# Decay exponents from constant triangles, ahead of the scores, and a depthwise convolution one step later

## What was changed

Three things change. The exponents come from a constant f16 triangle (on the stationary side) times a masked f16 copy of the decays, which is held as a high and a low part; they are written to banks 6 and 7 at the start of a step, before the inputs of the recurrence. GpSimd now makes four masked f16 tiles for a step rather than two in f32. The block convolution's accumulators move from those banks to SBUF; it runs a step later, in three portions between VectorE's operations of the recurrence, and the scores, the two halves of the pointwise sum and lin1 are put in another order on TensorE. The last scaling of a step's recurrence output, `carried_part`, is done at the start of the next step. Not shown: the f16 copies of the masks and the decays in the setup of a batch, where four operations are added, and the decays are now kept at or above -60000; `inputs`, `sources`, `pointwise` and `products` are split into the parts that the new order calls; a few waits follow the moved tiles.

```diff
@@ -240,6 +245,7 @@
         o1 = [wk([P, ROWS + 2, WP]) for k in range(2)]
         acc = [wk([P, T]) for k in range(2)]
         acc_odd = wk([P, T])
+        chain = [wk([P, T]) for k in range(2)]
         act1 = [wk([P, T]) for k in range(2)]
         s_sb = [wk([P, T // 2])[0:DS + NS, :] for k in range(2)]
...
@@ -261,7 +267,7 @@
         xdt = wk([P, M, 2, DI])
         Bw = wk([P, M, 2, DS])
         pr = [arena[:, at[0] + k * 2 * P:at[0] + (k + 1) * 2 * P].rearrange("p (a b) -> p a b", b=P) for k in range(6)]
-        am = [wk([P, M, P]) for d in "fb"]
+        am = [[wk([P, M, P], F16) for part in "hl"] for d in "fb"]
         Lm = [wk([P, M, P]) for d in "fb"]
         Mm = [wk([P, M, P]) for d in "fb"]
...
@@ -663,10 +670,14 @@
                 pool.tensor_copy(pd[g.slot][DS:P, :], dec[DS:P, bass.ds(g.i * -M + (NT - 1) * M, M)]).then_inc(pp_done, 1)
                 pool.wait_ge(pp_done, g.count(4))
+                pool.sem_inc(passed, 1)
+
+            def spread(g):
                 pool.wait_ge(d_done, g.back(1).count(2))
-                for d, mask in enumerate((gt, lt)):
-                    pool.tensor_tensor(am[d][:], mask[:].unsqueeze(1).to_broadcast([P, M, P]),
-                                       pp[g.slot][:, 3, :, d].unsqueeze(2).to_broadcast([P, M, P]), ALU.mult).then_inc(am_done, 1)
+                for d, (mask, first) in enumerate(((le_h, g.i * M), (ge_h, g.i * -M + (NT - 1) * M))):
+                    for part in range(2):
+                        pool.tensor_tensor(am[d][part], mask[:].unsqueeze(1).to_broadcast([P, M, P]),
+                                           par_h[d][:, part, bass.ds(first, M)].unsqueeze(2).to_broadcast([P, M, P]), ALU.mult).then_inc(am_done, 1)
             def gated(g):
                 pool.wait_ge(t1_done, g.count())
...
@@ -690,14 +701,17 @@
                 g = g and g.on(0)
                 if g and known(g) == 0:
                     params(g)
+                    spread(g)
+                if z:
+                    gated(z)
                 if n:
                     correct(n)
+                if g and known(g) != NT - 1:
+                    params(g.back(-1))
                 if z:
                     normed(z)
-                if g:
-                    gated(g)
                 if g and known(g) != NT - 1:
-                    params(g.back(-1))
+                    spread(g.back(-1))
             run(pool, step)
...
@@ -761,7 +775,7 @@
                     act.wait_ge(halo_done, u.count(2))
                     act.wait_ge(dw_chain, u.back(1).count(8))
                     for j in range(2):
-                        act.activation(chain_bank[j][:].rearrange("p (r w) -> p r w", w=W), block_source(u, j), ACT.Copy,
+                        act.activation(chain[j].rearrange("p (r w) -> p r w", w=W), block_source(u, j), ACT.Copy,
                                        scale=dww[:, j:j + 1]).then_inc(begun, 1)
             def smooth(t):
...
             def decays(g):
                 act.wait_ge(m_done, g.back(1).count(2))
                 for d in range(2):
                     act.wait_ge(d_done, g.count(2, d + 1))
-                    act.activation(Lm[d][:].rearrange("p m t -> p (m t)"), pb[2 + d][:], ACT.Exp).then_inc(l_done, 1)
+                    act.activation(Lm[d][:].rearrange("p m t -> p (m t)"), ex_bank[d][:], ACT.Exp).then_inc(l_done, 1)
             def squares(g):
                 act.wait_ge(yz_done, g.count())
...
@@ -810,21 +826,20 @@
             def step(t, g):
                 z = g and g.on(1)
                 g = g and g.on(0)
-                if t:
-                    take_lin(t)
                 if g:
-                    inputs(g)
+                    decays(g)
+                    inputs(g, 0)
                 if z:
                     squares(z)
                 if g:
-                    decays(g)
+                    inputs(g, 1)
                 if t:
                     smooth(t)
+                    take_lin(t)
                 if z:
                     take_y(z)
                 if t:
                     late(t)
-                if t:
                     begin_block_conv(t)
             def after(b):
...
@@ -948,23 +963,26 @@
                     dve.tensor_copy(o1[u.slot][:, ROWS + 1, :], o1[other][:, 1, :]).then_inc(halo_done, 1)
                     dve.tensor_copy(o1[other][:, 0, :], o1[u.slot][:, ROWS, :]).then_inc(halo_done, 1)
-            def block_conv(t):
-                u = t.on(3)
+            def block_conv(t, j0, j1):
+                u = t.on(4)
                 if not u:
                     return
-                dve.wait_ge(silu_done, u.back(2).count())
-
-                rows = lambda x: x[:].rearrange("p (r w) -> p r w", w=W)
-                for j in range(2, 9):
-                    bank_j = rows(chain_bank[j % 2])
+                if j0 == 2:
+                    dve.wait_ge(silu_done, u.back(2).count())
+
+                rows = lambda x: x.rearrange("p (r w) -> p r w", w=W)
+                for j in range(j0, min(j1, 9)):
+                    sum_j = rows(chain[j % 2])
                     if j < 4:
                         dve.wait_ge(begun, u.count(2, j - 1))
                     else:
                         dve.wait_ge(dw_chain, u.count(8, j - 3))
-                    dve.scalar_tensor_tensor(rows(acc_odd) if j == 7 else bank_j, block_source(u, j), dww[:, j:j + 1], bank_j,
+                    dve.scalar_tensor_tensor(rows(acc_odd) if j == 7 else sum_j, block_source(u, j), dww[:, j:j + 1], sum_j,
                                              ALU.mult, ALU.add).then_inc(dw_chain, 1)
+                if j1 < 10:
+                    return
                 dve.wait_ge(dw_chain, u.count(8, 7))
-                dve.tensor_tensor(acc[u.slot][:], acc_odd[:], chain_bank[0][:], ALU.add).then_inc(dw_chain, 1)
+                dve.tensor_tensor(acc[u.slot], acc_odd, chain[0], ALU.add).then_inc(dw_chain, 1)
             def pre(b):
                 cnt = [0]
...
@@ -1069,20 +1095,29 @@
                 z = g and g.on(1)
                 g = g and g.on(0)
                 tail = g and not t
+                if z:
+                    carried_part(z)
+                if t:
+                    block_conv(t, 2, 7)
                 if g:
                     value(g)
-                if t:
-                    take_conv(t)
                 if tail:
                     past(g, 0, 1)
-                if g:
-                    sources(g)
                 if z:
                     norm(z)
+                if g:
+                    scaled_x(g)
+                if t:
+                    block_conv(t, 7, 8)
+                if g:
+                    scaled_b(g)
                 if tail:
                     past(g, 1, 2)
                 if g:
                     mixes(g)
+                if t:
+                    block_conv(t, 8, 10)
+                    take_conv(t)
                 if tail:
                     past(g, 2, 4)
                 if g:
...
@@ -1095,8 +1130,6 @@
                     sums(g)
                 if tail:
                     past(g, 6, B - 1)
-                if t:
-                    block_conv(t)
             run(dve, step, pre)
...
@@ -1242,7 +1277,7 @@
                     pe.wait_ge(s_done, t.at(5).count())
                     pe.wait_ge(o1_done, t.at(3).count())
                     if g:
-                        pe.wait_ge(m_done, g.back(1).count(2))
+                        pe.wait_ge(m_done, g.count(2))
                     mm(misc_bank[:], lin1[:], x1[u.slot][:], start=True, stop=True).then_inc(lin_done, 1)
...
@@ -1296,24 +1330,28 @@
                         if m == M - 1:
                             ins.then_inc(g_done, 1)
-            def exponents(g):
+            def exponents(g, tail):
+                pe.wait_ge(l_done, g.back(1).count(2))
+                if tail and known(g) != 0:
+                    pe.wait_ge(st3_done, g.v * (2 * (B - 1)) + ((g.c - 1) * (B - 1) + 6))
+                for d, (mask, neg) in enumerate(((gt_h, neg_f), (lt_h, neg_b))):
+                    pe.wait_ge(am_done, g.count(4, 2 * d + 2))
+                    mm(ex_bank[d][:], ident_h[:], neg[:].rearrange("p m t -> p (m t)"), start=True, stop=False)
+                    mm(ex_bank[d][:], mask[:], am[d][0].rearrange("p m t -> p (m t)"), start=False, stop=False)
+                    mm(ex_bank[d][:], mask[:], am[d][1].rearrange("p m t -> p (m t)"), start=False, stop=True).then_inc(d_done, 1)
+
+            def chunk_states(g):
                 pe.wait_ge(xv_done, g.count())
                 pe.wait_ge(z_done, g.count())
-                for d, (mask, neg) in enumerate(((le, neg_f), (ge, neg_b))):
-                    pe.wait_ge(am_done, g.count(2, d + 1))
-                    mm(pb[2 + d][:], ident_h[:], neg[:].rearrange("p m t -> p (m t)"), start=True, stop=False, skip_group_check=True)
-                    for m in range(M):
```

(90 more changed lines are left out.)

## The program it belongs to

```python
o = einsum('bihw,io->bohw', x, lin1_w) + lin1_b          # pointwise
o = silu(depthwise_conv_3x3(o, dw_w) + dw_b)
s = einsum('bcl,cd->bld', o.reshape(b, c, h * w), fc_in_w)
y1 = mamba2(s, ...)                                      # forward in l
y2 = flip(mamba2(flip(s, 1), ...), 1)                    # backward in l
o = batch_norm(((y1 + y2) @ fc_out_w).T.reshape(b, c, h, w))
return sigmoid(einsum('bihw,io->bohw', o, conv4_w) + conv4_b) * x + x

def mamba2(u):                       # l = 16384, state 64 x 64, one head
    z, xBC, dt = split(u @ W_in)
    xs, Bm, Cm = split(silu(causal_conv4(xBC)))
    dt = softplus(dt + dt_bias); dA = exp(-dt * exp(A_log))
    h[t] = dA[t] * h[t-1] + outer(dt[t] * xs[t], Bm[t])
    y = (h[t] @ Cm[t] + D * xs) * silu(z)
    return (y * rsqrt(mean(y * y) + 1e-5) * norm_w) @ W_out
```

## The kernel as it stood

| What | Value |
|---|---|
| Median of 3 runs | 8149.92 us (8143.98 to 8153.1) |
| Profiled execution, its own time | 8148.63 us |
| Span of the profile | 8146.9 us |
| TensorE (PE) busy | 6818.6 us, 84% |
| VectorE (DVE) busy | 4703.4 us, 58% |
| ScalarE (ACT) busy | 3547.3 us, 44% |
| GpSimd (POOL) busy | 2190.7 us, 27% |
| HBM traffic | 177 GB/s over the span |

### Its profile

One profiled execution on the slowest core, in us unless ns is written; L12 is line 12 of the kernel. 1 busy time (PEld: TensorE's weight loads), 2 busy tenths in 40 slices (PEclk: granted clock), 3 DMA queues, 4 the chain that ended last, 5 costly groups with the idle time before them and its releaser, 6 DMA issues.

```text
span 8146.9 us, 204026 instructions
## 1 busy us (share of the span) xinstructions
PE 6818.6 (84%) x70276; PEld 4115.6 (51%) x70276; DVE 4703.4 (58%) x9532; ACT 3547.3 (44%) x5265; POOL 2190.7 (27%) x3611
## 2 busy tenths in 40 slices
PE   6777777777678997997997997998899799799766
PEld 2333333333335664664664665665666466466322
DVE  3333333333375775775775776677677577666533
ACT  2333333333234554554554554555455455333355
POOL 0000000000003443443443443443344344244100
PEclk8888888888898998998998998999999899899888
DMA  7888998888863443443443443443444344344699
GB/s 198 225 226 227 228 227 225 226 228 227 226 217 118 147 147 105 148 148 103 148 147 102 149 147 113 142 147 121 132 147 143 109 147 148 116 142 142 238 426 406
DMA packets 854351, 1447.52 MB, mean 178 GB/s; under 512 B 89764, under 2 KB 504068, under 8 KB 811908
## 3 DMA queue, kind: packets, MB, share of 16 engines
q1 hardware_dynamic: 854020, 1443.68, 59.4%
HBM read 885.54 MB, written 557.85 MB: 177 GB/s over the span
## 4 chain that ended last, share of the span: by engine, by line
PE 47%; DVE 9%; issue 7%; DMA 5%; ACT 3%; DVEq 1%; SPq 0%; POOL 0%; ACTq 0%; POOLq 0%
PE bank L1269 6%; PE bank L1276 6%; PE bank L1306 6%; DVE arena L1043 5%; PE bank L1295 3%; DMA result<-arena 3%; PE bank L1328 3%; PE bank L1235 3%; PE bank L1229 2%; PE bank L1246 2%; PE bank L1230 2%; PE bank L1231 2%; PE bank L1233 2%; ACT arena L798 2%; PE bank L1304 2%
## 5 line engine op out<-in xcount | busy, mean ns | idle before, releaser
L1179 PE MATMUL bank<-arena 32*128 32x512 f16 x15360 | 1057.9, 431 | 565.4 <-DVE arena L911 544.1
L964 DVE SCALAR_TENSOR_TENSOR bank<-arena,dww,bank 128x512 f32<-128x512 f32 x1536 | 1058.1, 750 | 134.0 <-ACT bank L764 134.0
L1179 PEld LDWEIGHTS bank<-arena 32*128 32x128 f16 x15360 | 426.3, 103 | 1191.4 <-issue 909.8
L754 ACT ACTIVATE arena<-bank,lin1b 128x512 f32<-128x512 f32 x256 | 176.6, 690 | 1391.2 <-DVE arena L967 1314.3
L682 POOL TENSOR_TENSOR rs<-ssq,minus_half 128x8 f32<-128x8 f32 x256 | 422.2, 1649 | 1240.5 <-DVE ssq L1066 1240.5
L911 DVE TENSOR_SCALAR arena<-bank 128x512 f32<-128x512 f32 x512 | 329.1, 685 | 644.2 <-PE bank L1179 638.8
L674 POOL TENSOR_TENSOR arena<-arena 128x512 f32<-128x512 f32 x256 | 325.9, 1273 | 1216.2 <-DVE arena L1052 1216.2
L731 ACT ACTIVATE arena<-bank 128x512 f32<-128x512 f32 x512 | 275.6, 589 | 828.9 <-PE bank L1179 824.8
L935 DVE SCALAR_TENSOR_TENSOR arena<-bank,cbias,arena 128x512 f32<-128x512 f32 x256 | 192.1, 750 | 728.3 <-PE bank L1236 689.6
L1043 DVE SCALAR_TENSOR_TENSOR arena<-arena,bank 64x64 f32<-64x64 f32 x2048 | 570.6, 279 | 60.2
L1276 PEld LDWEIGHTS bank<-wtok,arena 128*128 128x128 f32 x4096 | 480.4, 193 | 216.6 <-issue 216.6
(11 more groups left out here) (189 smaller groups left out, 13563.4 us busy)
## 6 DMA issues: line engine op xcount, KB each, us to landing
stack_spill<-arena SPq DMA_DIRECT2D x256, 1024.0 KB, 8.7
arena<-stack_spill SPq DMA_DIRECT2D x257, 512.0 KB, 4.1
arena<-s_spill SPq DMA_DIRECT2D x512, 256.0 KB
arena<-stack_spill SPq DMA_DIRECT2D x514, 192.0 KB, 2.6
arena<-y_spill SPq DMA_DIRECT2D x72, 1024.0 KB, 9.7
arena<-in_traw SPq DMA_DIRECT2D x128, 560.0 KB, 5.3
arena<-center_spill SPq DMA_DIRECT2D x257, 256.0 KB, 4.2
arena<-in_x SPq DMA_DIRECT2D x257, 256.0 KB, 4.6
```

The lines of the kernel that those rows point to most:

```text
L964: dve.scalar_tensor_tensor(rows(acc_odd) if j == 7 else bank_j, block_source(u, j), dww[:, j:j + 1], bank_j, ALU.mult, ALU.add).then_inc(d ...
L1179: ins = mm(bank[r][:], tw[g, j * TG:j * TG + 4 * MB], xx[g, bs, XB + COFF[j]:XB + COFF[j] + W], start=n == 0, stop=n == len(work) - 1)
```

## Timing with the edit

The kernel now needs 3.3% less time.

The changed kernel takes 7878.64 us (median of 4 runs, 7872.57 to 7897.5) against 8151.07 us before: a ratio of 0.9671, 95% interval 0.9653 to 0.9689. It is faster by 272 us. The profiled execution took 7897.5 us, the slowest of the four, with a span of 7895.4 us. It is 19 us above the median, so a step read from its trace may be some 0.07 us long (an estimate: 19 us over 256 steps).

What follows compares the result with a forecast made beforehand. The prediction took TensorE, busy 490.68 us of 500 us in the steps carrying both tile streams, to set the pace. Its terms, 8150 - 260 - 30 + 34, gave about 7890 us, range 7795 to 7985 us.

Steps and rivals of the forecast that it cites:

- TensorE sets the pace: In steps carrying both tile streams, TensorE is the fullest engine, busy 490.68 us of 500 us, one step every 18.34 us.
- Six 16-bit products at 0.22 us each: Decay exponents on TensorE take 1.32 us instead of 2.34 us, 1.02 us less in each of 256 steps, about 260 us.
- The order removes half of TensorE's waiting, 30 us: Reordering and splitting the block convolution removes half of TensorE's 0.34 us idle per step: 0.15 us x 224 steps, about 30 us.
- VectorE has room: In steps carrying both tile streams, VectorE is busy only 368.67 us of 500 us, so it has room on average.
- The start of a batch gives 34 us back: At each batch start the exponents wait for all four masked products: 4.2 us x 8 = 34 us lost.

## Review

### Why the prediction was right in its total, and wrong in its parts

**Main cause.** The gain of 272 us has two parts, and they add up. With the new form of the exponents alone in the old order the kernel took 7977.3 us, 174 us less than before; with the new order alone and the old form it took 8054.0 us, 98 us less; both together take 7878.6 us, 273 us less than the 8151.5 us measured beside those runs. So about two thirds are TensorE's shorter exponents and one third is the order, which took away waits of TensorE and a little of its work. Both act on TensorE, which was busy for 98.1% of the joint steps (those that carry both tile streams).

**TensorE sets the pace: right for the kernel before.** The joint step fell from 18.38 to 17.29 us and the total landed 11 us under the forecast of 7890 us.

**Six 16-bit products at 0.22 us each: right in the price, too large in the gain.** The last batch's chain shows all six at 0.22 us and 1.31 us in sum, against 2.34 us. But the prediction let nearly all of the 1.02 us reach the time in 256 steps, 260 us; the form brought 174 us in the old order and 175 us in the new. The most that it gave was 0.92 us, in a step of the last batch in the new order (17.73 to 16.81 us), where the chain has only TensorE with either form: at the new place the old form takes 2.21 us rather than 2.34 us. In the old order the chain then ran through GpSimd's norm and masked tiles (0.75 us a joint step and 0.15 us a step of the last batch were kept). In the new order VectorE came up, and 0.65 us a joint step were kept.

**The order removes half of TensorE's waiting, 30 us: mis-sized, it measured 98 us.** The term was worked out from the 0.34 us a step in which TensorE was idle in the joint steps, halved, and left the last batch out. (Half of 0.34 us in 224 steps would be 38 us; the prediction rounded down twice.) With the old form in the new order a joint step fell by 0.45 us (18.38 to 17.94), a step of the last batch by 0.67 us (18.40 to 17.73). In the last batch TensorE had waited some 0.68 us a step for the last scaling ahead of the next step's inputs, and with the order alone it no longer did. In the joint steps the 0.45 us are more than the idle time of 0.34 us: with the order alone the idle time fell to 0.11 us, and TensorE's busy time fell too, from 0.981 x 18.38 = 18.0 us to 0.994 x 17.94 = 17.8 us a step, of which the exponents' cheaper place is about 0.1 us. Which part of the order brings how much was not tried.

**VectorE has room: wrong.** This is the step that failed. The prediction took VectorE's 368.67 us of 500 us as room and did not price the move of the convolution's accumulators from PSUM to SBUF. With both tensors of a tap (one multiply and add of the convolution) in SBUF, the five taps beside GpSimd's sum and gate of the recurrence output went from 3.38 to 5.42 us, and VectorE is now busy for 385.47 us of 400 us. Two runs show the cost. With two of TensorE's six products left out, 0.43 us a step, the kernel gains 19 us where 256 steps of 0.43 us would be 110 us, so VectorE holds up the joint step. With GpSimd's sum and gate cut to an eighth, the five taps return to 3.52 us, TensorE is busy for 99.4% again, and the joint step falls to 17.09 us, the kernel by 50 us to 7828.2 us. So the taps cost about 0.20 us a joint step, 43 us over 217 steps; that run also shortens the way through the norm. Another estimate goes by TensorE alone, which would have allowed 17.94 - 0.92 = 17.02 us: the 17.29 us measured leave 0.27 us a joint step, 59 us, with VectorE.

**The start of a batch gives 34 us back: right in the wait, in size nearer 22 us.** The prediction let the exponents at the start of each of the 8 batches wait 4.2 us for four masked tiles. At the second batch TensorE stands still for 7.11 us ahead of the exponents, and the inputs of the recurrence start 6.76 us after GpSimd's first copy of the batch rather than 2.54 us, 4.2 us later. That this is the forecast figure is partly chance: with the old form and its two tiles in the new order they start as late (6.75 us), with two tiles fewer to wait for and longer products in their place. By then the exponents are done, and at the carried product (C times the state) about 3.1 us are left (19.4 rather than 16.3 us after that copy). The seven changes of batch became 19.5 us longer in all, 2.8 us each, which is some 22 us for eight (an estimate). The time up to the first carried product grew by 19.4 us, but 13.4 us of these had passed by GpSimd's first copy of that batch (2499.2 us after the start rather than 2485.8 us); the prediction has no term for these, and their cause stays open. With the old form in the new order the same two parts grew by 7.5 and 15.3 us.

**The errors nearly cancel.** The form was taken 260 - 174 = 86 us too large, the order 98 - 30 = 68 us too small, and the 34 us given back at the batches' starts, a term of its own in the forecast, lie inside the two measured parts: -86 + 68 + 34 = 16 us more gain than the 256 us summed up. That the total came so close is in good part luck: two errors of 86 and 68 us went opposite ways.

### What to carry to other kernels

Before work is taken from the fullest engine, price what moves on the next one: here the accumulators' move from PSUM to SBUF made VectorE, with a quarter of its time free, the new pace. When a change has a form and an order, run each alone: the sum shows whether they feed on the same wait. Idle time read on the fullest engine is only a rough guide to what an order gains (here 0.45 us a step came from 0.34 us idle); it is the run with the order alone that gives the size.

### What the runs showed of the hardware that was not expected

A VectorE `scalar_tensor_tensor` (128x512 f32) with one tensor in SBUF and one in PSUM took 0.75 us whatever GpSimd did (746 to 757 ns over 1536 of them). With both in SBUF it took up to 1.775 us beside a GpSimd `tensor_tensor` on SBUF, and its median over all 1792 stayed at 0.747 us; GpSimd's operation grew from a median of 1.27 to 1.62 us. Each pair loses on both sides. The Trainium skill, page "SBUF — State Buffer", section "Who interferes with whom", says that a VectorE instruction with two SBUF inputs contends with a GpSimd instruction that reads SBUF, and one with at most one SBUF input, outside its 2-port modes, does not; the two traces agree, with 1.775 us after against 0.757 us before at the most.

The same trade shows with f16 on GpSimd: two masked tiles on GpSimd took 2.03 us undisturbed and 2.93 us beside a VectorE addition of two SBUF tensors, which took 1.41 us at the median and 0.69 us at its shortest.
